# Attention loop of a perceiver block: three pieces of work take another place in the order of VectorE and ScalarE

### What is the reference?

```python
# cross-attention; x: (32, 32, 512), context xf: (32, 257, 384), 16 heads
xfn = _layernorm(xf, tln_g, tln_b)
q, k, v = xn @ q_w + q_b, xfn @ k_w + k_b, xfn @ v_w + v_b      # split into heads
w = softmax(einsum('bthd,bnhd->btnh', q, k) / sqrt(dh), axis=2)
x = x + einsum('btnh,bnhd->bthd', w, v)
# state-space scan over each batch item (32 tokens), 512 channels, 16 states
delta = softplus(x @ Wd + bd);  Bm = x @ Wb + bb;  Cm = x @ Wc + bc
h = exp(delta * A) * h + (delta * x) * Bm
y = sum(h * Cm, states) + x * D_skip
```

### What was edited?

At r = 3, where the scan block is the first of a tile, the context is normalised ahead of `softplus` and no longer behind `drive_block`. In the same step ScalarE does the first 8 of the 16 decay exponentials, then the first value copy, then the other 8, then the second value copy. At r = 0 the first two maxima of the scores are taken ahead of the product with C and no longer after the first halving sum.

```diff
+                if before and r == 0 and attend:
+                    maxima(b, p, (0, 1))
                 if before:
                     h, m = before
                     n = h * DB + m + 1
...
-                        if i == 0 and attend:
+                        if i == 0 and attend and r != 0:
                             maxima(b, p, (0, 1))
...
                 if r == 3 and one:
+                    if ahead:
+                        context_normalise(b + 2, p)
                     softplus(g - 1)
                 if attend:
                     maxima(b, p, (2, 3))
...
                 if now and r == 3:
                     drive_block(*now)
-                if ahead:
+                if ahead and not (r == 3 and one):
                     context_normalise(b + 2, p)
...
+                if now and r == 3:
+                    decay_exp(*now, range(0, 8))
+                    if attend:
+                        value_out(b, p, 0)
                 if now:
-                    decay_exp(*now, range(0 if r == 3 else 8, NS))
+                    decay_exp(*now, range(8, NS))
                 if attend:
-                    for n in range(NT):
+                    for n in range(1 if now and r == 3 else 0, NT):
                         value_out(b, p, n)
```

### What did one profiled run look like?

One profiled execution on the slowest core, in us unless ns is written; L12 is line 12 of the kernel. 1 busy time (PEld: TensorE's weight loads), 2 busy tenths in 40 slices (PEclk: granted clock), 3 DMA queues, 4 the chain that ended last, 5 costly groups with the idle time before them and its releaser, 6 DMA issues.

```text
span 1369.6 us, 20231 instructions
## 1 busy us (share of the span) xinstructions
PE 1240.4 (91%) x6638; PEld 974.0 (71%) x6639; DVE 922.2 (67%) x1381; ACT 722.9 (53%) x1736; POOL 89.5 (7%) x141
## 2 busy tenths in 40 slices
PE   4899999989899898989938999999999999999980
PEld 2477776767677676767725456698998989889870
DVE  5133359899898998989898982345566554566663
ACT  2355557677676766857664611244445444455550
POOL 4000000000000000000000004000000000000004
PEclk9999999999999999999968999999999999999995
DMA  6011020211102011020131006336465554657736
GB/s 228 18 39 28 17 90 27 88 27 46 58 15 89 25 61 42 14 100 5 62 127 63 0 6 232 93 116 187 132 205 176 165 173 145 192 174 219 229 116 203
DMA packets 153818, 138.15 MB, mean 101 GB/s; under 512 B 25138, under 2 KB 126820, under 8 KB 151588
## 3 DMA queue, kind: packets, MB, share of 16 engines
q1 hardware_dynamic: 150148, 125.22, 29.1%
q0 software_dynamic: 3616, 12.23, 2.7%
HBM read 122.54 MB, written 12.78 MB: 99 GB/s over the span
## 4 chain that ended last, share of the span: by engine, by line
PE 81%; DVE 10%; issue 3%; ACT 3%; DMA 1%; POOL 1%; DVEq 0%; POOLq 0%; ACTq 0%; SPq 0%
PE K L1369 12%; PE K L1377 12%; PE T L1550 10%; PE K L1550 10%; PE S L1558 8%; PE S L1387 4%; PE Y L1414 3%; PE S L1440 3%; PE R L1483 2%; PE Y L1558 2%; PE K L1323 2%; PE T L1431 2%; DVE work L795 2%; PE K L1431 2%; PE T L1355 2%
## 5 line engine op out<-in xcount | busy, mean ns | idle before, releaser
L1021 DVE TENSOR_TENSOR w_part<-ffn,w_part 128x1536 fp32r<-128x1536 f32 x91 | 159.9, 1757 | 91.0 <-ACT w_part L1273 90.6
L1369 PE MATMUL K<-work 128*128 128x257 f32 x768 | 182.2, 395 | 0.0
L1377 PE MATMUL K<-work 128*128 128x512 f32 x384 | 170.0, 592 | 0.0
L1162 ACT ACTIVATE work<-work 128x124 f32<-128x124 f32 x512 | 157.6, 390 | 18.2 <-DVE work L801 12.8
L1369 PEld LDWEIGHTS K<-work 128*128 128x128 f32 x768 | 148.3, 199 | 24.8 <-ACT work L1125 3.4
L1550 PE MATMUL T<-xgT,w_part 128*128 128x256 f32 (+1 forms) x1056 | 155.8, 297 | 3.4 <-DVE xgT L1027 3.3
L1550 PEld LDWEIGHTS T<-xgT,w_part 128*128 128x128 f32 x1056 | 148.6, 189 | 14.5 <-issue 6.1
L1550 PE MATMUL K<-xgT,w_part 128*128 128x256 f32 (+1 forms) x1056 | 155.1, 296 | 0.0
L1273 ACT CAST w_part<-ffn 128x1536 fp32r<-128x1536 f32 x91 | 134.1, 1476 | 27.6 <-PE Y L1558 27.3
L1550 PEld LDWEIGHTS K<-xgT,w_part 128*128 128x128 f32 x1056 | 145.8, 190 | 0.0
L801 DVE TENSOR_TENSOR_SCAN work<-work 128x2048 f32<-128x2048 f32 x32 | 141.4, 4420 | 0.9 <-ACT work L1162 0.3
(11 more groups left out here) (187 smaller groups left out, 1754.8 us busy)
## 6 DMA issues: line engine op xcount, KB each, us to landing
ffn<-in_L_ffn_Wg SPq DMA_DIRECT2D x91, 256.0 KB, 2.9
ffn<-in_L_ffn_Wu SPq DMA_DIRECT2D x91, 256.0 KB, 3.2
ffn<-in_L_ffn_Wd SPq DMA_DIRECT2D x91, 256.0 KB, 3.6
work<-bc_scratch SPq DMA_DIRECT2D x16, 1024.0 KB, 4.7
work<-in_ctx SPq DMA_DIRECT2D x32, 384.0 KB, 3.3
ffn<-slot_rows SPq DMA_DIRECT2D x9, 768.0 KB, 4.6
slot_outs<-y_out SPq DMA_DIRECT2D x8, 512.0 KB, 3.4
x_sb<-in_x SPq DMA_DIRECT2D x2, 1024.0 KB, 7.0
```

The lines of the kernel that those rows point to most:

```text
L1021: dve.tensor_tensor(w_part[:, c % WS, 1, :, :], w_raw[:, c % WS, :, :], w_part[:, c % WS, 0, :, :], ALU.subtract).then_inc(w_low, 1)
L1162: act.activation(later(decay[:, n, :]), later(dt[:, m, :]), ACT.Exp, scale=A_sb[:, m, n:n + 1]).then_inc(decay_ready, 1)
L1369: ins = mm(KV[m % 2][:, 0:N], k_w_sb[:, c, m * P:(m + 1) * P], ctxT[:, p, c, 0:N], start=(c == 0), stop=(c == CB - 1))
L1377: ins = mm(KV[n % 2][:, :], ctxT[:, p, c, n * P:(n + 1) * P], v_w_sb[:, c, :], start=(c == 0), stop=(c == CB - 1))
```

### How long did it take before?

| | before |
|---|---|
| median of the runs | 1372.15 us |
| the profiled execution: its time, its span | 1371.44 us, 1369.6 us |
| TensorE matmul busy | 1240.4 us (91%) |
| VectorE busy | 922.2 us (67%) |
| ScalarE busy | 722.9 us (53%) |
| share of the chain that ended last: TensorE, VectorE, ScalarE | 81%, 10%, 3% |

### Faster or slower?

The kernel now needs 1.1% less time.

| | before | after |
|---|---|---|
| median of the runs | 1372.38 us (4 runs) | 1356.62 us (4 runs, 1356.37 to 1357.89) |
| ratio to before, 95% interval | | 0.9888 [0.9875, 0.9901] |
| the profiled execution: its time, its span | 1371.44 us, 1369.6 us | 1356.78 us, 1354.9 us |
| one tile in the loop | 81.75 us | 79.08 us |
| border step (end of the outputs to the next context transposes) | 23.56 us | 21.08 us |

The kernel is 15.8 us faster by the medians and 14.7 us between the two profiled executions. By the starts of the context transposes, the attention loop (from the second group of transposes to the last one) took 586.9 us before and 572.3 us after: 14.6 us lie there, all at the six borders of a tile, 1.0 us at the first and 2.6 to 3.1 us at each of the others. Start-up was 1.3 us shorter and the part behind the loop 1.25 us longer; these two cancel.

What follows compares the result with a forecast made beforehand. The prediction took TensorE to bound the loop, busy 76.11 of a tile's 81.75 us. Gains of 5 x 2.9 + 1.5 = 16 us, with the expert stage starting earlier by as much, gave 1356 us, range 1349 to 1365.

Steps and rivals of the forecast that it cites:

- The border costs 4.31 + 1.41 = 5.7 us: At a tile's border: TensorE idles 4.31 us for the context normalisation, then keys take 7.00 us against 5.59 a step later.
- The normalising moved is nearly free: Ahead of softplus: the 0.86 us normalisation fits VectorE's 1.56 us idle time; transposes follow the outputs about 4.3 us earlier.
- The keys end at about 369.5 instead of 373.45: TensorE behind the border: second key block still waits for the second value copy, near 364.7 us; first block runs meanwhile.
- The maxima let the exponentials start when the scores are there: Step r = 0: two maxima (estimated 0.7 us) ahead of the product with C keep the gain from being lost.
- The strongest way to the other side: Scores late behind ScalarE's copies, maxima hold VectorE ahead of its product with C; loop VectorE-held, 1377 us; slower 0.02.
- 2.9 us per tile: Gain reckoned as kept per tile at five of the six borders, out of transposes about 4.3 us earlier.
- 1.5 us at the first border: Gain perhaps at the first of six borders, which has no second normalisation ahead of it.
- what VectorE holds back: Behind the keys: VectorE gains only the 0.86 us taken off the border; scan and product with C come no earlier.

### Why was the prediction right in its time and only in part in its reason?

The forecast was 1356 us, from 1349 to 1365; measured were 1356.62 us, against 1372.38 us before. The time held. The step that put a price on the border did not.

**The main cause.** At a tile's border two chains ended at the same point, the second half of the scores of the next tile's first item. One is TensorE's: 4.31 us of waiting for the context normalisation, then keys and scores. The other runs through VectorE: second sum (the scan's output added to x, with the statistics of the sum), softmax scaling, product with B, context normalisation, scan, product with C, first halving sum, and only then the maxima that the softmax exponentials need. From the statistics of the second sum to the first softmax exponential this took 15.37 us before and 12.74 us after; the 2.63 us between them are nearly the gain per tile (81.75 to 79.08 us, 2.67 us). The change shortens both chains: the normalisation ahead of softplus frees TensorE and takes 0.59 us off VectorE's chain up to the scan, and the maxima ahead of the product with C and the first sum let ScalarE's exponentials come another 2.04 us sooner. Neither does it alone. With the normalisation alone moved the kernel took 1373.17 us, a ratio of 1.0001 to before: a border step (from the end of the outputs to the next context transposes) took 23.13 us against 23.56 where the clock stayed up, and longer at two of five borders, where it fell behind the wait for the exponentials. With the value copy and the maxima moved but not the normalisation it took 1378.6 us, because VectorE then stood 2.80 us in the maxima, waiting for late scores. With the normalisation and the value copy moved but not the maxima it took 1380.08 us: the exponentials came 14.75 us after the statistics, and behind a wait of 3.1 to 3.4 us for them TensorE ran at 1.2 GHz for a while. The value copy counts for least: with both copies put back behind all 16 decay exponentials the kernel took 1361.69 us, and the loop 574.0 us against 572.3.

**"The border costs 4.31 + 1.41 = 5.7 us" failed.** The two numbers were read rightly, but they were no price: the wait stood beside a VectorE chain that ended 0.08 us after TensorE's. With the normalisation alone moved, the wait of 4.31 us was replaced by 2.21 us for the value copies and 3.21 us for the exponentials. The 1.41 us of slower keys cost nothing that the runs show: with TensorE kept busy through the idle time the keys took 5.37 us at full clock, and the kernel 1371.62 us against 1372.18 for before on the same chip.

The clock's part is seen in the rows: after 4.31 us of idle time the granted clock was 0.59 on average over the first 3.6 us of the next work, so most of that went by at 1.2 GHz, and with the idle time filled it was 1.00. The Trainium skill, "TensorE: Matmul & The Clock Gate", Part 1 on the clock gate, states that the array runs at 1.2 GHz after idling and at 2.4 GHz when it has been busy; these rows agree. What the fall costs depended on who was late. In the kernel before it was hidden behind VectorE; with the maxima left in their old place it hit the scores and the values, which took up to 6.79 instead of 5.32 us.

**"The normalising moved is nearly free" held.** VectorE's idle time ahead of softplus fell from 1.56 to 0.79 us, and the transposes follow the outputs at once.

**"The keys end at about 369.5 instead of 373.45" held.** After, the keys end 8.30 us after the end of the outputs; counted from the end of the outputs before (361.38) that is 369.7. The second key block waits 1.23 us for the second value copy, as forecast.

**"The maxima let the exponentials start when the scores are there" held only in part.** The forecast took this move as what keeps the gain from being lost, and so it was: without it the kernel was slower than before. But the exponentials did not start with the scores: the maxima ended at 365.9 us, the exponentials began at 367.43, because on ScalarE 8 decay exponentials stand ahead of them that wait for the scan (1.43 us). With the softmax exponentials put first, TensorE's wait of 1.37 us there went away, but only 0.42 us of a tile was gained, because the next normalisation and the next maxima on VectorE then made TensorE wait; the loop gained 2.2 us, the part behind it lost 1.9 us at a lower granted clock, and the kernel took 1356.84 us.

**The strongest way to the other side, maxima that wait for late scores and hold VectorE, did not come.** After the change the maxima began without a wait, 0.77 us after the scores had begun. It did come where the normalisation was left in its old place: there VectorE stood 2.80 us, and the kernel took 1378.6 us.

**The sizes.** Forecast were 2.9 us per tile and 1.5 us at the first border, 16 us in sum; measured 2.6 to 3.1 us per tile, 1.0 us there, and 14.6 us over the loop. VectorE gained 0.59 us up to its scan, not 0.86, and its product with C came no earlier, as the maxima now stand ahead of it. The forecast had the keys end 3.95 us sooner and kept 2.9 us of that, so that about 1.05 us went to what VectorE holds back; measured, the scores began 3.77 us sooner and 1.29 us went to the longer wait for the exponentials, which leaves the 2.48 us of the border step. The forecast named VectorE there but did not follow its chain to the exponentials, and the 2.9 us had no row behind it: that it came so near is luck.

The Trainium skill, "Perfetto Trace Analysis", Optimization Strategy under Identifying Performance Opportunities, advises to find the gaps on the engine that bounds the kernel and what blocks them, and to let those dependencies start sooner. The trace agrees only for the whole change: the gap of 4.31 us named its blocker rightly, but to let that alone end sooner left the time as it was (ratio 1.0001, interval 0.9991 to 1.0011).

### What carries over to other kernels?

Before a long wait is priced, ask what ends next behind it: look at the following meeting point of the engines and at the idle time there; 0.08 us of it is a sign that a second chain may be just as long. Whether that chain stands by itself or only follows the late engine shows when the late engine alone is made faster, as by filling its idle time. If it stands by itself, cut both, or neither. On in-order engines, what feeds another engine (here two maxima of 0.7 us in all) belongs ahead of long work that only feeds its own engine, but only once its input is there in time, or it holds that work up.

### What did the runs show of the hardware?

The same fall of TensorE's clock after 3 to 4 us of idle time was free in one place and costly in another. In the kernel before, the idle time filled with dummy transposes kept the clock at 1.00 and returned nothing (0.9994), while with the maxima left in their old place the values behind the scores' wait took up to 1.5 us longer (6.79 against 5.32 us). With the normalisation alone moved, one execution has both: with the fall on the keys (7.16 us) a border step took 23.12 us, without it (keys 5.47 us) 23.13 us, and with the fall on the values (6.88 us) 25.98 us.

Nor did an idle time of one length always bring the fall. With the value copies left in their old place, 2.22 us ahead of the keys left them at 5.47 us at one border and at 7.16 us at the next, in the same execution. With the normalisation alone moved, the values took 5.32 us behind an idle time of 3.21 us and 6.88 us behind one of 3.19 us.
